# Splitting 1096 output columns 232, 432, 432 instead of 364, 366, 366

## The edit

Group 0 becomes 232 columns wide and the other two 432. Everything sized by `WB` follows: seven products, weight differences, block sums. `x_nat`, which lay over the first group's raw weights, gets a buffer of its own, the overlaid buffers are placed anew, `r_diag` changes place, and the scratch that is reserved for dynamic DMA is set to 1024. The order of instructions and all waits stay.

```diff
--- before.py
+++ after.py
@@ -44,7 +44,7 @@
 REP = P // K
 AGG_BANK = 2
 GS = 160
-WB = 366
+WB = 432
 HK = 4
 TS = 256
 ROW_HI, ROW_LO = 64, 96
@@ -52,8 +52,8 @@
 
 
 G = 3
-WIDTH = [364, 366, 366]
-FIRST = [0, 364, 730]
+WIDTH = [232, 432, 432]
+FIRST = [0, 232, 664]
 NCOL = GZ + D
 assert sum(WIDTH) == NCOL
 
@@ -98,19 +98,18 @@
 
         raw_at = place()
         w_raw = sb("w_raw", [P, KC * NCOL])
-        x_nat = over("x_nat", [P, 2, D], raw_at)
-        u2 = over("u2", [P, WB], raw_at + 8192)
-        u3 = over("u3", [P, WB], raw_at + 9664)
-        lora2 = over("lora2", [P, 2, ER], raw_at + 11136)
+        u2 = over("u2", [P, WB], raw_at)
+        u3 = over("u3", [P, WB], raw_at + 4 * WB)
+        lora2 = over("lora2", [P, 2, ER], raw_at + 8 * WB)
         late_at = raw_at + 4 * KC * WIDTH[0]
         s_raw = [over(f"s_raw{n}", [P, D // 2], late_at + 2048 * n) for n in range(2)]
         c22 = over("c22", [P, WB], late_at + 4096)
-        S_AT = {1: 5568, 2: 19328, 3: 9664, 4: 15232}
+        S_AT = {1: 6912, 2: 23552, 3: 11008, 4: 17280}
         s_hi = {n: over(f"s{n}_hi", [P, D // 2], late_at + at, F32R) for n, at in S_AT.items()}
         s_lo = {n: over(f"s{n}_lo", [P, D // 2], late_at + at + 2048, F32R) for n, at in S_AT.items()}
         zl_hi = over("zl_hi", [P, WB], late_at + S_AT[1], F32R)
-        zl_lo = over("zl_lo", [P, WB], late_at + S_AT[1] + 1472, F32R)
-        small_at = late_at + 13760
+        zl_lo = over("zl_lo", [P, WB], late_at + S_AT[1] + 4 * WB, F32R)
+        small_at = late_at + 15104
         zg = over("zg", [P, 2, GZ], small_at)
         top2 = over("top2", [P, 2, 8], small_at + 576)
         top2_at = over("top2_at", [P, 2, 8], small_at + 640, U32)
@@ -124,19 +123,20 @@
         w_lo = sb("w_lo", [P, KC * NCOL], F32R)
         nat_at = place()
         w_nat = sb("w_nat", [P, NAT, D])
+        r_diag = sb("r_diag", [P, KC, P])
         w_sum = over("w_sum", [P, D], nat_at + 8192)
         t_hi = {1: sb("t1_hi", [P, HK * WB], F32R), 2: sb("t2_hi", [P, HK * WB], F32R),
                 4: over("t4_hi", [P, HK * WB], nat_at, F32R)}
         t_lo = {1: sb("t1_lo", [P, HK * WB], F32R), 2: sb("t2_lo", [P, HK * WB], F32R),
                 4: over("t4_lo", [P, HK * WB], nat_at + 4 * HK * WB, F32R)}
         r_col = sb("r_col", [P, KC])
-        r_diag = sb("r_diag", [P, KC, P])
         g_part = sb("g_part", [P, GZ])
         w_gate = sb("w_gate", [P, GZ])
         par_at = place()
         par = sb("par", [P, C_ALL])
         b_hi = over("b_hi", [P, D], par_at, F32R)
         b_lo = sb("b_lo", [P, D], F32R)
+        x_nat = sb("x_nat", [P, 2, D])
         xt_raw = sb("xt_raw", [P, 2, D])
         xt_hi = sb("xt_hi", [P, 2, D], F32R)
         xt_lo = sb("xt_lo", [P, 2, D], F32R)
@@ -1488,7 +1488,7 @@
 
     xt = a["x"].reshape(TILES, P, KC, P).transpose(0, 3, 2, 1).reshape(TILES, P, D)
 
-    nc = bacc.Bacc("TRN2", target_bir_lowering=False, num_devices=1)
+    nc = bacc.Bacc("TRN2", target_bir_lowering=False, num_devices=1, dynamic_dma_scratch_size=1024)
     arrays = {"x_in": a["x"], "xt_in": xt, "wext_in": wext, "wn_in": a["L0_ffn_W_base"], "bt_in": bt, "small_in": small}
     arrays = {k: np.ascontiguousarray(v) for k, v in arrays.items()}
     aps = [nc.dram_tensor(k, v.shape, mb.dt.from_np(v.dtype), kind="ExternalInput").ap() for k, v in arrays.items()]
```

## The program it belongs to

```python
h = gelu(gelu(cond @ W0 + b0) @ W1 + b1)
att = softmax(h @ W2 + b2)                                # 32 x 8
agg_w = einsum('bk,koi->boi', att, weight[..., 0])        # 32 x 64 x 64
y = einsum('boi,bih->boh', agg_w, x) + (att @ bias_k)[:, :, None]
yf = y.reshape(-1, 1024)                                  # 2048 tokens
gate_probs = softmax(yf @ gate_W.T)
weights, sel = top_k(gate_probs, 2); weights /= weights.sum()
w_dense = zeros(T, 8).at[sel].add(weights)
lora = einsum('ter,eor->to', einsum('td,erd->ter', yf, A) * w_dense[:, :, None] * 2.0, B)
out = x + (yf @ W_base.T + lora).reshape(32, 64, 1024)
```

## Where the time went without the edit

| | before |
|---|---|
| median of the timed runs | 242.6 us |
| span of the profiled execution | 243.0 us |
| TensorE matmul busy | 237.2 us, 98%, x1384 |
| VectorE busy | 176.8 us, 73%, x440 |
| ScalarE busy | 104.9 us, 43%, x229 |
| VectorE busy in 60 to 70, 70 to 80, 80 to 90 us | 9.81, 9.43, 8.57 us |
| VectorE busy in 110 to 135 us | 17.33 us |
| all waits of TensorE that the profile names | 1.1 + 0.4 + 0.4 + 0.3 us |
| one t_sum or t_low half, 128 x 732 | 0.87 us |

### Profiler output for the unedited kernel

How to read it: one execution, slowest core, us unless ns; L and a number is a source line. 1 busy time by engine, 2 the same in 40 slices (tenths; PEclk the granted TensorE clock), 3 DMA queues, 4 the chain that set the end, 5 groups by cost and what they waited for, 6 DMA issues and landing times.

```text
span 243.0 us, 4137 instructions
## 1 busy us (share of the span) xinstructions
PE 237.2 (98%) x1384; PEld 231.3 (95%) x1384; DVE 176.8 (73%) x440; ACT 104.9 (43%) x229; POOL 9.1 (4%) x27
## 2 busy tenths in 40 slices
PE   7999999999999999999999999999999999999994
PEld 5899999989999999999999999999999999999993
DVE  1896848559999987886757865885758865885754
ACT  3858487756525334343054323343055223443120
POOL 4000014300000000000000000000000000000000
PEclk9999999999999999999999999999999999999999
DMA  6999937406260242048200770047200870055013
GB/s 168 398 403 315 409 115 256 186 9 252 113 232 3 93 138 119 0 142 261 117 0 0 260 260 0 0 154 255 109 3 0 273 246 0 1 162 185 3 55 118
DMA packets 12173, 35.31 MB, mean 145 GB/s; under 512 B 2560, under 2 KB 2944, under 8 KB 12160
## 3 DMA queue, kind: packets, MB, share of 16 engines
q1 hardware_dynamic: 12160, 35.15, 41.1%
HBM read 26.73 MB, written 8.39 MB: 145 GB/s over the span
## 4 chain that ended last, share of the span: by engine, by line
PE 81%; DVE 8%; DMA 6%; ACT 2%; issue 1%; DVEq 0%
PE z_ps L1345 8%; PE z_ps L1347 8%; PE z_ps L1346 8%; DMA w_nat<-wn_in 4%; PE z_ps L1322 3%; PE s_ps L1322 3%; PE s_ps L1346 3%; PE s_ps L1345 3%; PE z_ps L1321 3%; PE z_ps L1323 3%; PE s_ps L1321 3%; PE s_ps L1323 3%; PE s_ps L1347 3%; PE z_ps L1150 2%; PE z_ps L1151 2%; PE o_ps L1173 2%
## 5 line engine op out<-in xcount | busy, mean ns | idle before, releaser
L1150 PE MATMUL z_ps<-w_hi,xt_hi 128*128 128x366 f32 (+1 forms) x88 | 30.2, 344 | 0.0
L1151 PE MATMUL z_ps<-w_lo,xt_hi 128*128 128x366 f32 (+1 forms) x88 | 29.3, 333 | 0.0
L1152 PE MATMUL z_ps<-w_hi,xt_lo 128*128 128x366 f32 (+1 forms) x88 | 29.2, 332 | 0.0
L617 ACT ACTIVATE s_hi<-s_raw 128x512 fp32r<-128x512 f32 x24 | 15.0, 629 | 18.9 <-DVE s_raw L963 18.3
L967 DVE TENSOR_TENSOR s_lo<-s_raw,s_hi 128x512 fp32r<-128x512 f32 x24 | 16.1, 688 | 4.5 <-ACT s_hi L617 4.2
L613 ACT ACTIVATE z_hi<-z_ps 128x364 fp32r<-128x364 f32 (+1 forms) x12 | 5.7, 476 | 27.7 <-PE z_ps L1347 21.8
L1150 PEld LDWEIGHTS z_ps<-w_hi,xt_hi 128*128 128x128 f32 x88 | 16.9, 192 | 0.3 <-issue 0.2
L1151 PEld LDWEIGHTS z_ps<-w_lo,xt_hi 128*128 128x128 f32 x88 | 16.9, 192 | 0.2 <-issue 0.2
L1152 PEld LDWEIGHTS z_ps<-w_hi,xt_lo 128*128 128x128 f32 x88 | 16.8, 191 | 0.0
L1044 DVE TENSOR_TENSOR u<-u,z_ps 128x366 f32<-128x366 f32 x18 | 9.6, 533 | 9.5 <-PE z_ps L1347 9.5
L972 DVE TENSOR_TENSOR xt_lo<-xt_raw,xt_hi 128x1024 fp32r<-128x1024 f32 x11 | 13.4, 1221 | 3.6 <-ACT xt_hi L621 3.6
(11 more groups left out here) (233 smaller groups left out, 667.7 us busy)
## 6 DMA issues: line engine op xcount, KB each, us to landing
x_nat<-x_in SPq DMA_DIRECT2D x16, 512.0 KB, 4.5
xt_raw<-xt_in SPq DMA_DIRECT2D x14, 512.0 KB, 4.1
out<-out_sb SPq DMA_DIRECT2D x14, 512.0 KB, 2.9
w_nat<-wn_in SPq DMA_DIRECT2D x8, 512.0 KB, 5.7
w_raw<-wext_in SPq DMA_DIRECT2D x8, 366.0 KB, 8.9
w_raw<-wext_in SPq DMA_DIRECT2D x4, 364.0 KB, 5.9
xt_raw<-xt_in SPq DMA_DIRECT2D x4, 256.0 KB, 5.3
out<-out_sb SPq DMA_DIRECT2D x2, 329.0 KB, 2.6
```

What stands on the lines that cost most here:

```text
L617: nc.scalar.activation(s_hi[n][:, :], s_raw[n % 2 if n != 4 else 1][:, :], ACT.Copy).then_inc(s_hi_ready, 1)
L1150: nc.tensor.matmul(dst, hi, w_cols(w_hi, g, k), start=(k == 0), stop=False)
L1151: nc.tensor.matmul(dst, hi, w_cols(w_lo, g, k), start=False, stop=False)
L1152: last = nc.tensor.matmul(dst, lo, w_cols(w_hi, g, k), start=False, stop=(k == KC - 1))
```

## Measured

The kernel now needs 0.67% more time.

With the split 232, 432, 432 the kernel takes 244.4 us (median of four runs, 243.87 to 245.15) against 242.86 us of the even split beside it: ratio 1.0067, 95% interval 1.0044 to 1.0090, so it is slower by about 1.6 us. Three of the four runs have a mean granted clock of 1.00 (243.87, 243.89 and 244.89 us), one has 0.993 (245.15 us). The profile after comes from a fifth execution, of 248.23 us with a mean granted clock of 0.986, which the ratio leaves out: TensorE's clock fell twice in it, at 10 to 20 us and at 80 to 90 us.

What follows compares the result with a forecast made beforehand. TensorE was taken to bound the kernel, busy 237.2 of 243.0 us; the first pair ends about 1.2 us late, five later pairs give back 1.4 us, the tail takes 0.2 us: about zero, 242.5 us, range 241.2 to 243.8 us.

Steps and rivals of the forecast that it cites:

- TensorE's early gain: First pair: narrower matmuls come first, so TensorE itself would reach the s_lo product at about 84.1 us, not 86.05 us.
- the chain's earlier start: VectorE's chain from the weight differences begins about 1.0 us earlier, tile 2's first group being 24 narrower matmuls ahead of it.
- the slack at s_lo: First pair, kernel before: s_lo is ready at 84.10 us and TensorE takes it at 86.05 us.
- the price of a wait: First pair: TensorE, there at about 84.1 us, loses only the time until s_lo is ready at about 85.5 us.
- the gain of the later pairs: Five pairs after the first, at 0.28 us less per pair, give back 1.4 us.
- VectorE's added work: Before the first pair's s_lo: four differences and eight low parts widen, 1.9 us more, less 0.2 us for narrower z copies.
- Each pair gains 0.28 us: In each of six pairs, 48 narrower matmuls save 2.28 us and 84 wider ones add 2.00 us; mixing and LoRA unchanged.
- the wider matmuls of the first pair: After s_lo in the first pair, 72 wider matmuls add 1.7 us, so that pair ends about 1.2 us late.
- the tail: End of the kernel: wider last add, store and matmuls take 0.2 us.
- Slower case: If VectorE's chain does not start earlier, TensorE resumes a further 1.0 us late: 243.6 us; slower by over 0.2% had 0.33.

## Looking back

### Why the prediction was wrong

The forecast was no change, 242.5 us in a range of 241.2 to 243.8 us. Measured were 244.4 us, 1.6 us more than the kernel before.

**The main cause.** In the first of the six pairs TensorE, sped up by the narrow group, waits 1.9 us for VectorE, slowed by the wider weight blocks: VectorE's chain from the weight differences to s_lo (the low parts of two sums of x, which TensorE's product of s2 and t2 needs) takes 28.86 us in place of 27.59 us, so TensorE's early gain is lost and more. With VectorE's weight work at full width this wait, of 1.9 to 2.0 us, is there in all three traces of the wide split; with six half blocks of that work (four differences and two low parts) cut to 8 columns the wide split took 241.83 us and the wait was down to 0.3 us, while the same cut on the even split changed nothing (242.49 us, ratio 0.9991).

Two things come on top. Behind the wait the wide split needs 1.3 us more than the even one up to its end, also where nothing waits (158.2 against 156.9 us from the product of s2 and t2, with VectorE's weight work cut in both), as five later pairs give back little. And behind such a wait TensorE's granted clock can fall, so that it runs at 1.2 in place of 2.4 GHz for some 3 us. Most of the 1.6 us of the timed runs is not this: three of the four had a mean clock of 1.00.

Two wide kernels whose TensorE starts agree show the parts. One kept the wait (only its late bias was cut, span 244.8 us), the other is the one with the weight-block cut (span 239.9 us). Position of TensorE in the first, less that in the second:

| point | lag, us | added there |
|---|---|---|
| end of tile 2's second mixing (56.81 against 56.70 us) | 0.11 | start |
| first LoRA matmul of tile 2 (61.59, 60.09) | 1.50 | 1.39, waits for z_lo and b_lo |
| product of s2 and t2 (84.95, 81.72) | 3.23 | 1.73, wait for s_lo |
| first matmul after the product of s1 and t1 (91.68, 86.85) | 4.83 | 1.60, half rate |
| last LoRA pair (241.09, 236.28) | 4.81 | none |

Nothing is added after 92 us. The cut is not all that differs between these two: VectorE's chain began at 54.97 us in the second and at 56.21 us in the first, 1.24 us apart, so part of the lag at tile 2 comes from that. The waits of tile 2 hide in part: TensorE's timeline in the kernel with the wait kept names 0.69 and 0.26 us as idle, while the distances between the starts are 1.06 and 0.73 us where 0.20 us is usual.

```profile
59.80 0.36 PE L1166 MATMUL o_ps<-z_hi,blk_lo 128*128 128x432 f32 x1
60.86 0.46 PE L1169 MATMUL o_ps<-z_lo,blk_hi 128*128 128x432 f32 x1 [0.69 <-DVE z_lo L725]
61.59 0.34 PE L1173 MATMUL o_ps<-b_hi,lora_t 128*128 128x160 f32 x1 [0.26 <-DVE b_lo L748]
```

Now the steps one by one. Those that failed are the chain's earlier start, the slack at s_lo, the price of a wait and the gain of the later pairs.

- *TensorE bounds the kernel, and the first pair is where the narrow group's early gain meets VectorE's chain.* Right. This is where the time went.
- *VectorE's added work: 0.16 us for each of twelve halves, 1.7 us net.* Nearly right in the work, too large in its effect. Four differences went from 3.53 to 4.08 us and two low parts from 1.74 to 2.02 us, 0.14 us a half, so 1.5 us net. But the chain was not without a pause, as the prediction had it: 0.22 us of idle time ahead of 80.22 us was filled, and the chain grew by 1.27 us.
- *VectorE's chain would begin 1.0 us earlier, because tile 2's first group is narrower.* This step failed as it was put, since it left out a condition. ScalarE stands between TensorE and VectorE, and waits for a DMA. TensorE's narrower group does reach ScalarE about 1 us earlier (44.26 us with the late bias cut, against 45.34 us in the even split with the new buffers), but then ScalarE needs the last block of the natural weights. ScalarE's timeline in the wide kernel with the late bias cut:

```profile
44.26 0.35 ACT L485 ACTIVATE z_hi<-z_ps 128x232 fp32r<-128x232 f32 x1
45.84 1.06 ACT L499 ACTIVATE w_nat<-w_nat 128x1024 f32<-128x1024 f32 x1 [1.23 <-DMA w_nat<-wn_in]
...
48.74 0.52 ACT L493 ACTIVATE blk_hi<-agg 64x64 fp32r<-64x64 f32 x2
```

  The block lands at 45.8 us, ScalarE needs it ahead of blk_hi, and VectorE's chain hangs on blk_hi. So it was in three of the four wide traces, and two of them, whose starts agree with the even split's, began the chain at 56.21 and 56.31 us, 0.4 us later than the even split with the new buffers (55.85 us). In the fourth, the kernel with the weight-block cut, which does not differ from the others up to there, the block had landed in time:

```profile
44.45 1.06 ACT L499 ACTIVATE w_nat<-w_nat 128x1024 f32<-128x1024 f32 x1
```

  There the chain began at 54.97 us, 0.9 us earlier than the even split's. The lead reaches VectorE when the DMA lets it.
- *TensorE takes s_lo at 86.05 us, and the s_lo of 84.10 us is what it needs.* This failed too, by 1.1 us. The semaphore is awaited at a count of two; the second s_lo, at 85.20 us, is the one that counts. The even split had 0.16 us of slack at this place and not 1.3 us. With the second s_lo (ended at 85.89 us), the chain's 1.27 us and its start in the two profiles (58.30 us before, 57.78 us after), it comes to 86.64 us, as measured.
- *What a wait costs is its own length.* This was assumed without being said, and does not hold everywhere: behind a wait of 1.9 to 2.0 us the clock fell in all three traces that have one (0.84, 0.83 and 0.83 in 80 to 90 us), and the half rate cost 1.6 us more. The Trainium skill describes it in "TensorE: Matmul & The Clock Gate", section "HAM oscillation — how this bites in real kernels": a stream of matmuls that is broken by waits for DMA of some 3 to 5 us is throttled again, and takes up its work at the low clock. The traces here agree in what follows a wait, with 0.36 us between 432-column starts in place of 0.20 us, and show it behind shorter waits, of 1.9 to 2.0 us, for VectorE.
- *Each pair gains 0.28 us.* Right in sign and mis-sized: it is 0.07 us (27.21 to 27.14 us). 48 matmuls save 56 ns each (168 to 112 ns), 2.7 us, and 84 cost 30 ns more each (167.5 to 197.5 ns), 2.5 us; mixing and LoRA, counted as neutral, take about 0.1 us. The slope is 0.42 ns a column from 232 to 364 and 0.45 ns from 366 to 432. The prediction used 0.36 ns, though the distances that it quotes, 0.14 us for 292 columns and 0.17 us for 366, give 0.41 ns, to no better than 0.01 us. So the five later pairs gave back 0.3 us and not 1.4 us, and this alone puts the sum 1.1 us too low. By the Trainium skill (same page, "Back-to-back issue gap") an isolated matmul of N columns is followed after N/2.4 + 2.5 ns, an estimate of 99 ns for 232 columns and 182.5 ns for 432; the traces show 112 and 197 ns for this stream, and they decide.
- *Behind the product of s2 and t2 the wider matmuls of the first pair add 1.7 us, and the tail 0.2 us.* The first is right: from there to the second pair it is 14.23 us before and 15.97 us in the wide kernel with the weight-block cut. The tail is not longer: from the last LoRA pair to the end of the span it is 4.1 us before and 3.7 us after.
- *Slower case: 243.6 us if VectorE's chain does not start earlier.* This was the branch that came true where the DMA landed late, priced without the second s_lo, the half rate and the true gain of a pair.

What stays open: the three runs after with a mean clock of 1.00 have no trace, so neither their wait nor the start of VectorE's chain is shown. An estimate from the traces: the chain's start, 28.9 us to the product, 158.2 us from there to the end without half rate, and 1.7 us from span to time give 243.8 us for a chain that starts at 54.97 us and 245.0 us for one that starts at 56.2 us. The runs took 243.87, 243.89 and 244.89 us. So the landing of one DMA may be what sets the two apart; no run tested it.

### What to carry to other kernels

A change that makes one engine faster early in a stage and slower late in it needs slack at the meeting points between; read that slack for the count that the semaphore is awaited at, and in the stage where helpers do extra work, not in the steady loop. Whether an operation starts earlier is decided by its latest releaser, here in three of four traces a DMA behind ScalarE, so follow the chain back before crediting a shift. A kernel that keeps TensorE streaming pays for a wait twice where the clock falls behind it.

### What the runs showed of the hardware

The fall of the clock can come with a delay, and it lasts: in the kernel with only the late bias cut the wait ended at 84.95 us, eight matmuls still started 0.19 to 0.31 us apart, and then the distance grew to 0.36 us until about 90 us. In the kernel after the clock fell within 0.2 us of the wait's end. Over executions it is not certain either: mean clocks of the wide split's five runs were 1.00 three times, 0.993 and 0.986, while all eight runs of the two other wide kernels that kept the wait had 0.991 to 0.993. A run with one such fall takes 245.2 to 246.8 us, where the unthrottled ones took 243.9 to 244.9 us.

An engine's saved time can go at once into a wait for a store: with the late bias cut to 8 columns, 2.1 us less on VectorE became 0.7 us by the next output add, whose buffer a DMA was still reading, and 0.2 us by the second s_lo.
